# Second attention with stationary values, probabilities in four column quadrants, and score products in 64-row halves

## The diff under test

The exponentials stay float32 and are written once. The product with them has the values as stationary operand, 32 columns to a head (8 values, a one, zeros), and streams 256 columns of probabilities; the products of four heads write four groups of 32 partitions of one bank. The result is transposed, so it is copied out, transposed back and then divided. Queries and keys of the two heads of a unit lie in partitions 0 to 63 and 64 to 127 (48 rows of products, 51 with the maxima), and their score products alternate. Heads g and g + 8 now make a unit. The zero fill of the keys' tile goes. The maxima begin one expert earlier and those of batch 1 have units in slots 0 to 2, those of batches 2 and 3 in slots 10 to 19. The query weights are permuted beforehand, the splits of queries move wholly to GpSimd, the ternary weights to VectorE, and the splitting of `x4T` from VectorE to GpSimd. The loop has 44 slots in place of 43. The core of the diff (removed code that the section above shows is left out):

```diff
-    KROWS = TERMS * 2 * DK
-    KFULL = KROWS + 6
-    QPART = [0, 0, 0, 1, 1, 2]
-    KPART = [0, 1, 2, 0, 1, 0]
+    KROWS = TERMS * DK
+    KFULL = KROWS + 3
+    KPART = [0, 0, 0, 1, 1, 2]
+    SPLIT = ((0, 3), (3, 2), (5, 1))
     HG = NH // 2
-    VW = 2 * DK + 1
+    VP = 32
+    PER = P // VP
     NSELF = 3
...
+    NP = 12
+    N = B * NG
+    LAST = 12
...
+    SLOTS = range(N + LAST)
     BESIDE = {n: [] for n in SLOTS}
-    for u in range(FIRST, B * NG):
-        BESIDE[(u - FIRST) // 2 if u < 2 * NG else max(u - AHEAD, (u - NG + 2) // 2)].append(u)
-
-    PARTS_AT = {min(n for n in SLOTS if NG * b + NG - 1 in BESIDE[n]) + min(b, 2): b for b in range(1, B)}
+    for n, units in ((0, (10, 11)), (1, (12, 13)), (2, (14, 15)), (10, (16,)), (11, (17, 18)), (12, (19,)), (13, (20, 21)), (14, (22, 23)),
+                     (15, (24, 25)), (16, (26,)), (17, (27, 28)), (18, (29,)), (19, (30, 31))):
+        BESIDE[n] = list(units)
+
...
-        pT = area[:, 0:4 * QT * S].rearrange("p (m n) -> p m n", m=4)
-        pT_hi = area[:, 4 * QT * S:7 * QT * S].bitcast(F16).rearrange("p (m n) -> p m n", m=6)
-        pT_lo = area[:, 7 * QT * S:10 * QT * S].bitcast(F16).rearrange("p (m n) -> p m n", m=6)
+        pT = area[:].rearrange("p (m n) -> p m n", m=NP)
+        oT = sb("oT", [P, 2, QT * S])
...
         def ffn_bank(b, i):
             return i if b == B - 1 else 7
 
         def early(e, c):
-            w = FC * (e - E // 2) + c - EARLY
-            return w if w >= 0 else None
...
-            sp.dma_start(k_st[0:KFULL, :, :], part[0:KFULL, 1:2, :].to_broadcast((KFULL, NH, NT * P))).then_inc(d_kz, 16)
-            sp.wait_ge(d_kz, 16)
...
+            write_queries(0)
+            load_queries(0)
+            write_maxima(0)
+            load_maxima(0)
+            write_maxima(1)
+            write_queries(1)
+            load_maxima(1)
+            load_queries(1)
+            for b in range(2, B):
+                write_maxima(b)
+                load_maxima(b)
+                store(b - 2)
...
+                own(nc.gpsimd.tensor_copy(part[:, 0, c], k32[:, c]))
+                own(nc.gpsimd.tensor_tensor(k32[:, c], k32[:, c], part[:, 0, c], ALU.subtract))
+                own(nc.gpsimd.tensor_copy(part[:, 1, c], k32[:, c]))
+                nc.gpsimd.tensor_tensor(part[:, 2, c], k32[:, c], part[:, 1, c], ALU.subtract).then_inc(g_qpart, 1)
...
-                        nc.gpsimd.tensor_tensor(pT_lo[:, m % 6, :], pT[:, m % 4, :], pT_hi[:, m % 6, :], ALU.subtract).then_inc(g_plo, 1)
...
-                             start=True, stop=True)
+                if w in (2 * NG, 2 * NG + 1):
+                    pe.wait_ge(v_o2, w - 1)
...
+                rows = slice(HG * DK * j, HG * DK * j + KROWS)
+                for qt in range(QT):
+                    ins = mm(bank[:, score_bank(w), qt * S:(qt + 1) * S], q_st[rows, g, b * S + qt * P:b * S + (qt + 1) * P],
+                             k_st[rows, g, b * S:(b + 1) * S], start=True, stop=True)
                 ins.then_inc(p_s1, 1)
...
             def maxima(u):
...
+                    pe.wait_ge(d_qr[b // 2], 16 * 2 * len(SPLIT))
                 for qt in range(QT):
-                    score(QT * u + qt)
-
-            last7 = [(v_max, QT * NG)]
+                    for j in range(2):
+                        rows = head_rows(j, KROWS)
+                        ins = mm(bank[:, 4 + j, qt * S:(qt + 1) * S], q_st[rows, g, b * S + qt * P:b * S + (qt + 1) * P],
+                                 k_st[rows, g, b * S:(b + 1) * S], start=True, stop=True)
+                        if qt == QT - 1:
+                            ins.then_inc(p_s1, 1)
...
+            def scores_T(n):
+                b, g = divmod(n, NG)
+                if g == 0:
+                    pe.wait_ge(d_mr[b], 32)
+                if n == 0:
+                    pe.wait_ge(d_kone, 32)
...
+                for kt in range(QT):
+                    for j in range(2):
+                        rows = head_rows(j, KFULL)
+                        ins = mm(bank[:, (2 * n + j) % 3, kt * S:(kt + 1) * S], k_st[rows, g, b * S + kt * P:b * S + (kt + 1) * P],
+                                 q_st[rows, g, b * S:(b + 1) * S], start=True, stop=True)
+                        if kt == QT - 1:
+                            ins.then_inc(p_s2, 1)
+
+            def values(k):
+                b, group = divmod(k, FC)
+                half, pair = divmod(group, 2)
+                if k == 0:
+                    pe.wait_ge(v_v1, 2)
+                    pe.wait_ge(v_max, 2 * NG)
+                if k == 2:
+                    pe.wait_ge(a_gelu, 2 * E * FC)
+                if b and pair == 0:
+                    pe.wait_ge(v_o1, 2 * b - 1) if half == 0 else pe.wait_ge(v_x3, b)
+                pe.wait_ge(a_exp, PER * (k + 1))
+                for kt in range(QT):
+                    for i in range(PER):
+                        m = PER * k + i
+                        head = NG * (i % 2) + 2 * group + i // 2
+                        ins = mm(bank[VP * i:VP * (i + 1), PV_BANK[half], pair * S:(pair + 1) * S], v_ext[:, QT * b + kt, head, :],
+                                 pT[:, prob_slot(m), kt * S:(kt + 1) * S], start=(kt == 0), stop=(kt == QT - 1))
+                ins.then_inc(p_pv, 1)
+
+            def outputs_T(b, half):
+                pe.wait_ge(v_oT, b + 1) if half == 0 else pe.wait_ge(a_oT, b + 1)
                 for qt in range(QT):
...
+                    for pair in range(2):
+                        ins = tr(bank[:, PV_BANK[half], (2 * qt + pair) * P:(2 * qt + pair + 1) * P],
+                                 oT[:, half, pair * S + qt * P:pair * S + (qt + 1) * P], ident[:])
+                ins.then_inc(p_oT, 1)
...
-            def probs(n):
-                for j in range(2):
-                    m = 2 * n + j
-                    act.wait_ge(p_s2, m + 1)
-                    if n >= 2:
-                        vector = vector_splits(n - 2, j)
-                        act.wait_ge(v_plo if vector else g_plo, low_done(n - 2, j, vector))
-                    fn(pT[:, m % 4, :], bank[:, 4 + j, :], ACT.Exp).then_inc(a_exp, 1)
-                    if n >= 3:
-                        act.wait_ge(p_pv, m - 5)
-                    fn(pT_hi[:, m % 6, :], bank[:, 4 + j, :], ACT.Exp).then_inc(a_phi, 1)
+            def probs(m):
+                act.wait_ge(p_s2, m + 1)
+                if m in (4, 8):
+                    act.wait_ge(p_o2, 2 * E - 2 + m // 4)
+                if m >= NP and m % PER == 0:
+                    act.wait_ge(p_pv, (m - NP) // PER + 1)
+                fn(pT[:, prob_slot(m), :], bank[:, m % 3, :], ACT.Exp).then_inc(a_exp, 1)
...
-            def divide(b, g):
-                o = bank[:, PV_BANK[g], 0:QT * HG * VW].rearrange("p (q h w) -> p q h w", q=QT, w=VW)
-                dve.wait_ge(p_pv, NH * b + HG * (g + 1))
+            def outputs(b):
+                dve.wait_ge(p_pv, FC * b + 2)
+                if b:
+                    dve.wait_ge(p_oT, 2 * b - 1)
+                cp(oT[:, 0, :], bank[:, PV_BANK[0], :]).then_inc(v_oT, 1)
...
+            def divide(b, half):
+                o = bank[:, PV_BANK[half], :].rearrange("p (q h w) -> p q h w", q=QT, w=VP)
+                dve.wait_ge(p_oT, 2 * b + half + 1)
                 if b:
                     dve.wait_ge(p_o1T, b)
-                own(cp(o_sum[:], o[:, :, :, DK + 1:VW]))
-                nc.vector.reciprocal(rinv[:], o[:, :, :, DK])
-                own(tt(o_sum[:], o[:, :, :, 0:DK], o_sum[:], ALU.add))
-                stt(o1[:, :, g * HG:(g + 1) * HG, :], o_sum[:], col(DV),
-                    rinv[:].rearrange("p q (h a) -> p q h a", a=1).to_broadcast((P, QT, HG, DK)), ALU.mult, ALU.mult).then_inc(v_o1, 1)
-
-            def low_probs(m):
-                dve.wait_ge(a_phi, m + 1)
-                tt(pT_lo[:, m % 6, :], pT[:, m % 4, :], pT_hi[:, m % 6, :], ALU.subtract).then_inc(v_plo, 1)
+                if b or half:
+                    dve.wait_ge(v_o1, 2 * b + half)
+                own(nc.vector.reciprocal(rinv[:], o[:, :, :, DK]))
+                for qt in range(QT):
+                    heads = o1[:, qt].rearrange("p (j g) v -> p g j v", j=2)[:, half * FC:(half + 1) * FC]
+                    ins = tt(heads, o[:, qt, :, 0:DK].rearrange("p (g j) v -> p g j v", j=2),
+                             rinv[:, qt].rearrange("p (g j a) -> p g j a", j=2, a=1).to_broadcast((P, FC, 2, DK)), ALU.mult)
+                ins.then_inc(v_o1, 1)
 
```

More of the change, by code:

```diff
@@ L161, in score_bank, with prob_slot @@
         def score_bank(w):
[L162 to L169, removed]
+            return (6 if w < 2 * NG else 4) + w % 2
+        def prob_slot(m):
+            return (m + 2 * FC) % NP
         def ffn_bank(b, i):
@@ L274, in load_queries @@
             def load_queries(h):
[L275 to L283, removed]
+                sp.wait_ge(d_qw[h], 32)
@@ L284, in _, with write_maxima, load_maxima @@
+                for j in range(2):
```

(181 more changed lines are left out.)

276 lines of the change are left out of this document (113 added, 163 removed).

## The program it belongs to

```python
q = (layernorm(x) @ Wq + bq).reshape(4, 256, 16, 8).transpose(0, 2, 1, 3)
k = (ctx @ Wk + bk).reshape(4, 256, 16, 8).transpose(0, 2, 1, 3)
v = (ctx @ Wv + bv).reshape(4, 256, 16, 8).transpose(0, 2, 1, 3)
attn = softmax(einsum('bhqd,bhkd->bhqk', q, k) / sqrt(8))
out = einsum('bhqk,bhkd->bhqd', attn, v)
x = x + out.transpose(0, 2, 1, 3).reshape(4, 256, 128) @ Wo + bo
x = x + (relu(x @ W1q.T + b1) @ W2q.T + b2)      # W1q, W2q: ternary weights
```

## Where the time went without the edit

| | us |
|---|---|
| time, median of 3 | 270.69 (270.23 to 270.95) |
| the profiled execution's own time | 270.81 |
| its span | 268.8 |

### Its profile

The page is one execution under the profiler, slowest core; times in us unless marked ns, Lnnn a source line. Parts: engine busy times, 40 slices in busy tenths (PEclk is TensorE's granted clock), DMA queues, the critical chain, the costliest instruction groups (busy, mean ns, idle before and its releaser), DMA issues.

```text
span 268.8 us, 4795 instructions
## 1 busy us (share of the span) xinstructions
PE 220.3 (82%) x1778; PEld 172.3 (64%) x1778; DVE 155.6 (58%) x403; ACT 153.3 (57%) x272; POOL 104.6 (39%) x99
## 2 busy tenths in 40 slices
PE   2796889999999999999996564498979956976825
PEld 2375658888886887888885333376757834864715
DVE  0977956333353252213558979089698789568240
ACT  2268266755464445655430286579679867997102
POOL 1600113000270059780000139559796767366020
PEclk9999997999999999999999588555555965595577
DMA  7897333321014551081000002800000000000000
GB/s 189 296 298 213 96 85 94 98 67 33 15 61 110 76 81 29 21 142 16 2 0 0 7 2 84 97 9 2 0 7 2 21 1 7 4 20 2 0 21 20
DMA packets 13285, 15.64 MB, mean 58 GB/s; under 512 B 850, under 2 KB 8512, under 8 KB 13264
## 3 DMA queue, kind: packets, MB, share of 16 engines
q1 hardware_dynamic: 13264, 15.36, 24.2%
HBM read 9.72 MB, written 2.20 MB: 44 GB/s over the span
## 4 chain that ended last, share of the span: by engine, by line
PE 58%; DVE 18%; issue 8%; DMA 5%; ACT 5%; POOL 5%; SPq 1%; POOLq 0%; DVEq 0%; ACTq 0%
PE bank L504 21%; PE bank L493 5%; PE bank L495 5%; PE bank L494 5%; PE bank L561 5%; DVE xn L933 4%; PE bank L652 4%; PE bank L712 3%; DVE nm L1094 2%; DMA w_raw<-q_scr 2%; DMA x_sb<-in_x 2%; DVE st L922 2%; POOL rstd L310 2%; POOL area L383 2%; ACT area L874 2%
## 5 line engine op out<-in xcount | busy, mean ns | idle before, releaser
L803 ACT ACTIVATE area<-bank,cols,sc 128x512 f32<-128x512 f32 x64 | 49.5, 776 | 43.8 <-PE bank L495 43.5
L504 PEld LDWEIGHTS bank<-w_raw,area 128*128 128x128 f32 x512 | 67.9, 194 | 9.0 <-issue 0.3
L504 PE MATMUL bank<-w_raw,area 128*128 128x128 f32 (+1 forms) x512 | 68.5, 277 | 0.0
L383 POOL TENSOR_TENSOR area<-area 128x512 f16<-128x512 f32 x47 | 55.6, 1202 | 32.5 <-ACT area L874 32.4
L1094 DVE TENSOR_REDUCE nm<-bank 128x2 f32<-128x512 f32 x64 | 42.1, 684 | 26.2 <-PE bank L561 25.9
L871 ACT ACTIVATE area<-bank 128x512 f32<-128x512 f32 x64 | 39.1, 611 | 13.8 <-PE bank L652 11.3
L310 POOL TENSOR_TENSOR rstd<-vps,minus_half 128x4 f32<-128x4 f32 (+1 forms) x10 | 9.6, 958 | 82.6 <-DVE vps L927 82.5
L874 ACT ACTIVATE area<-bank 128x512 f16<-128x512 f32 x64 | 39.2, 613 | 0.0
L1074 DVE SCALAR_TENSOR_TENSOR acc<-bank,lg,acc 128x128 f32<-128x128 f32 x56 | 15.7, 343 | 38.5 <-PE bank L504 33.5
L561 PE MATMUL bank<-k_st,w_raw 96*128 96x256 bf16 x128 | 30.1, 335 | 9.5 <-DVE nm L1094 6.0
L652 PE MATMUL bank<-w_raw,k_st 102*128 102x256 bf16 x128 | 34.7, 367 | 3.2 <-ACT area L874 2.9
(11 more groups left out here) (182 smaller groups left out, 297.1 us busy)
## 6 DMA issues: line engine op xcount, KB each, us to landing
k_st<-part SPq DMA_DIRECT2D x1, 3264.0 KB
w_raw<-in_L_ffn_W SPq DMA_DIRECT2D x1, 2048.0 KB, 9.0
k_st<-k_scr SPq DMA_DIRECT2D x12, 128.0 KB
w_raw<-q_scr SPq DMA_DIRECT2D x12, 128.0 KB, 4.6
k_scr<-part SPq DMA_DIRECT2D x1, 768.0 KB, 3.3
q_scr<-part SPq DMA_DIRECT2D x2, 384.0 KB, 2.9
ctx_sb<-in_ctx SPq DMA_DIRECT2D x1, 512.0 KB, 4.1
x_sb<-in_x SPq DMA_DIRECT2D x1, 512.0 KB, 5.4
```

The source lines that it names most:

```text
L383: nc.gpsimd.tensor_tensor(pT_lo[:, m % 6, :], pT[:, m % 4, :], pT_hi[:, m % 6, :], ALU.subtract).then_inc(g_plo, 1)
L504: ins = mm(bank[:, 4 + par, t * P:(t + 1) * P], hid[:, par, c, t * P:(t + 1) * P], w, start=(c == 0 and t == 0), stop=(c == FC - 1 and t = ...
L803: fn(hid[:, par, c, :], bank[:, c, :], ACT.Gelu, scale=col(DESC), bias=cols[:, bass.ds(R_B1 + e * FC + c, 1)]).then_inc(a_gelu, 1)
```

## Timing with the edit

Slower: a run takes 4.4% more time than it did.

The changed kernel takes 282.64 us (median; 281.63 to 284.56) beside 270.82 us before on the same chip: a ratio of 1.0435, with a 95% interval of 1.0362 to 1.0509. It is slower by 11.8 us. All ratios here are of undisturbed executions; two of the experiments (one unit to a slot, the clearing moved to the front) were profiled in a disturbed one, whose total time is not read.

The account below looks back on a forecast made before the run. VectorE was to lead the second attention: from 146 us, 63 us of its work and 9 us of gaps reach 218; a 20.5 us tail and 2 us outside the span give 240 us, 8 times in 10 between 230 and 254.

Parts of the forecast that it names:

- The removed work: Second attention: the second exponential (39 us of ScalarE), low-half subtractions (14.8 us on VectorE) and 512 small products go.
- The price of the new product: Second attention, TensorE: 128 float32 products of 256 columns cost 22 us, run four at a time in column quadrants.
- the way to a slower kernel that was named: Second attention: quadrants do not overlap, TensorE needs 31 + 90 us after 146, end near 289; slower by over 0.3%: 0.07.
- The reserve: Second attention, TensorE: score pairs (0.43 us) may overlap in row halves; a possible gain left out of the sum.
- With some 9 us of gaps ... the last unit ends near 218: Second attention: 146 us plus 63 us of VectorE work plus 9 us of gaps, from maxima bunched in few slots.
- The experts' end, taken as 146 us as before: Start of the second attention: the sum begins at 146 us, the same time as in the kernel before.
- The wait for the second half of the queries, counted as gone: Third batch's early scores: a wait of 2.83 us writing, 7.9 us until reads land, goes; scores come eight slots later.
- The tail: After the last unit: projection, layer norm and feed-forward take 20.5 us, where they took 19.8 us.

## Afterwards

### Why the prediction was wrong

The prediction was 240 us, from a second attention bound by VectorE with small gaps; measured were 282.6 us.

The main cause of the slowdown is when things are done, not what is done. The experts end 12.6 us later than before (last addition at 157.9 us, not 145.2). And the slots of the second attention (from the first transposed score to the last) take 91.0 us where they took 91.7, though VectorE is busy in them for 45.7 us in place of 69.0 and ScalarE for 39.4 in place of 71.7, since the engines wait for one another. With the order of the early units and of the transfers changed, the first early score moved and two waits added on GpSimd, and with every operation of the change kept, the kernel took 265.2 us, 0.974 of the time before, with TensorE as busy in the slots as in the changed kernel (60.9 us for 61.7). That is still 25 us above the forecast. In its slots TensorE waits 8.5 us for reduces and 7.8 us for the maxima's way through memory; no run removes these waits, so what they cost is open.

- **The removed work** (about 39 us of ScalarE, the low halves, 512 small products). Right. ScalarE's second exponential, the low halves and the 512 small products are gone, and ScalarE is busy for about 43 us between 160 and 260 us, near the 40 forecast. But ScalarE's exponentials now wait 46.7 us for scores, so this did not shorten the slots by itself.
- **The price of the new product.** Forecast: 22 us for 128 float32 products of 256 columns, four at a time. Eight took 1.86 us at the lower level of the clock and 1.00 at full speed, so the 23.2 us for which they are busy in all are as forecast. Beside them the copies and transposes of the result were put at about 1 us a batch on each of two engines, an estimate that named no row; a copy of one bank took 0.69 us on VectorE. The quadrants do overlap, and the way to a slower kernel that was named (no overlap, 289 us) is not what happened; that its time lies near the 282.6 us is chance.
- **The reserve** (score pairs that may overlap in row halves). Two alternating pairs of scores take 0.65 us at the lower clock where one pair took 0.43. The halves do overlap. But the same alternation makes both banks of a unit be filled and freed together, and with each head's bank released by itself and no alternation in the early scores the kernel was faster (276.3 us).
- **"With some 9 us of gaps ... the last unit ends near 218".** This step failed, and it is the largest. It took VectorE as the fullest engine, with 63 us of work in the 72 us from the experts' end to the last unit. Measured from the last addition to the last transposed score are 99.7 us, with VectorE busy for 51.7, so its gaps are 48 us and not 9. TensorE, put at 57 us, is busy for 65.8 and is the fuller one. The sum took the busy time of one engine and added a small allowance, though both banks' hand-over could be read in the diff: `maxima(u)` waits for `v_max` of both heads before the first product. A unit then costs 1.99 us, 1.29 of VectorE and 0.70 of waiting, and TensorE's program order holds the transposed scores behind it. With banks released head by head the kernel took 276.3 us, and with one unit to a slot and the queries sent first, 272.5.
- **The experts' end, taken as 146 us as before.** This step failed as well. The end was put at nothing gained or lost, without a reason, though the diff moves work into that stage. Two pieces of GpSimd work, the clearing of the new values' tile and the keys' split, which could start earlier once the zero fill was gone, held the gate operations (3.45 us for 8 columns) and cost TensorE 4.3 us; with two waits that put them behind the gates the kernel took 278.7 us. The earlier start of the early scores ran into the transfer of the queries: starting two chunks later gave 280.1 us, with the experts' end about 2.6 us earlier by it. Another 3.8 us are the early scores among the experts, 0.43 us each for 0.22; that is read from the spacing of the additions and no run isolates it. Some 1.3 us of the 12.6 stay open.
- **The wait for the second half of the queries, counted as gone.** It was not. The forecast had these units eight slots later; they moved from slot 5 to slot 10, five slots on, and the write now stands in the queue behind the maxima of batch 1 and starts at 181.8 us, where it started at 163.6. The reads take six issues of 0.6 to 0.8 us each and land at 195.7 us (before 174.4). TensorE waited 3.7 us, before 3.5: most of the 2.83 and 7.9 us of transfer that the forecast counted here had never been TensorE's waiting.
- **The tail.** Forecast were 20.5 us behind the last unit. Measured from the last transposed score it is 22.2 us, and before it was 23.2: off by 1.7 us.

### What to carry to other kernels

Where every engine is busy for less than its stretch, ask who hands what to whom: two buffers that are freed and filled as a pair are one buffer, and its period is the sum of both sides. When a dependency is removed, look up what it held back, for that work now starts earlier and may land on something small and critical. And a time at which an unchanged stage ends is a term of the sum like any other once the diff moves work into that stage.

### What was not expected of the hardware

- A GpSimd operation in flight held VectorE operations with both sides in SBUF until it ended: an operation on 8 columns took 3.45 us beside a clearing of 3.51 us. Four later ones, of 0.99, 2.04, 1.06 and 2.11 us, ended with a cast or a subtraction on GpSimd. The additions of the first expert began as the last of these ended.
- Four column quadrants work on float32: 8 products of 256 columns in 1.00 us at full clock, where four products of 128 columns over the whole array take 0.89 us. That is 16 such products' worth in the time of 4.5, a factor of 3.6. The Trainium skill (TensorE: Matmul & The Clock Gate, Measured speedup vs the span model) gives a factor of 2.38 for three column tiles of 512 columns; no run here has three tiles.
- Between products over the whole array, a score of two products in 64 rows costs 0.43 us, and one in 96 rows costs 0.22 us. The eight float32 entries behind it go from 0.89 to 1.09 us in the chain of waits. Why is open.
